# Preparing the weights of two feed-forward layers on VectorE instead of GpSimd, in a two-layer vision tower

## The chip, the cores and the metric

One core of a Trainium2 chip runs the whole program. The metric is the time of one execution in device microseconds (us): the median of several runs, and beside it one profiled execution. Five engines run side by side and meet only through semaphores: TensorE (PE in the rows, its weight loads PEld) multiplies matrices into PSUM, VectorE (DVE) and GpSimd (POOL) do elementwise work, ScalarE (ACT) does activations, and SyncE (SP) issues all DMAs. Each engine runs its own instructions strictly in their written order.

## The reference, cut to what matters

64 images give 64 x 196 tokens of 192 numbers. Four residual blocks follow; `ffn0` and `ffn1` are the ones whose weights the change touches.

```
h = patches @ W_tok.T + b                                  # tokens
h = h + attn0(layernorm(h))                                # linear attention + gated FFN     (phase A)
# ffn0                                                                                        (phase B)
tern(W) = sign(W) * (|W| > quantile(|W|, 0.5)) * mean(|W|)
u = gelu(layernorm(layernorm(h)) @ tern(W1).T + b1)
h = h + layernorm(u) @ tern(W2).T + b2
# attn1: softmax attention over the 64 images, per token                                      (phase C)
h = h + attn1(layernorm(h))
# ffn1                                                                                        (phase C)
q(x, a) = round(clip(x / a, -8, 7))
x1 = gelu(q(layernorm(h), mean(alpha_a1)) @ q(w1, alpha_w1).T * alpha_w1 * mean(alpha_a1) + b1)
x2 = q(clip(x1, -10, 10), mean(alpha_a2)) @ q(w2, alpha_w2).T * alpha_w2 * mean(alpha_a2) + b2
h = h + x2
```

All tensors are float32. `W1`, `w1` are 768 x 192 and `W2`, `w2` 192 x 768: on chip 1152 or 1536 columns of up to 128 partitions each.

## The kernel before

The program has three phases, one after the other, with a barrier of all engines between them: A (tokens, `attn0`), B (`ffn0`) and C (`attn1` and `ffn1` fused). A phase starts by loading the first rows of the residual stream, which the phase before has stored to device memory.

**Phase B** takes 49 couples of 256 tokens through a software pipeline of six stages, written by `pipeline`: each engine's `body` holds, in hand-written order, what that engine does for the couples in flight; the first seven and the last steps are unrolled, the rest is a loop of two steps. For one couple: VectorE takes the layernorm statistics (L1566, L1569), GpSimd computes the scale in seven small operations (L1538 to L1544) and normalises half of the columns (L1546), VectorE the other half (L1576); TensorE transposes (L1435), ScalarE copies with gamma and beta (L1493), TensorE multiplies by W1 (L1420, L1423), ScalarE applies gelu (L1483), VectorE squares and sums (L1638 to L1658), TensorE multiplies by W2 and sums the squares (L1448, L1453), VectorE forms the variance (L1626 to L1629), GpSimd its inverse root (L1529), VectorE writes the new rows (L1646).

The ternary weights are made on chip as `(w > t) - (w < -t)`. The thresholds come from `make_thresholds` on VectorE. `first_weights` (VectorE, L1603 and L1604) does W1 once all twelve DMAs of the list `loads` (W1 in four pieces, the identity, biases, gamma and beta) have landed. `second_weights` on GpSimd (L1514 to L1518) does W2: it stands behind the first couple's normalising, and the second couple's comes behind it. Then ScalarE scales W2 (L1470) and TensorE forms a bias row and column means (L1403, L1407) before the second couple's L1420.

**Phase C** takes 98 tiles of 128 tokens, two tiles to a couple. A tile's attention runs in five stages: statistics (VectorE L2240, L2241), scale (GpSimd L2142, L2143), normalising into `c_y` (VectorE L2262), transposing `c_y` (TensorE L1966), queries and keys (L1904), values (L1896), scores (L1933), row maxima and differences (VectorE L2247, L2254), exponentials, the weighted sum (L2035), projection (L1953). Once per couple the feed-forward network follows: L2004, L1912, gelu on ScalarE, clipping on VectorE (L2231), rounding on GpSimd (L2171, L2172), L1993.

The integer weights of `ffn1` are prepared inside phase C: VectorE inverts the scales (`invert_scales`, L2200 and L2201) before its first tile and derives the small constants after its second (`prepare_ffn`, L2210 to L2225); GpSimd does `quantize` in six steps, multiply (L2129), clip (L2131) and round to bfloat16 (L2133) for w1 and then for w2, one step at the end of each of the tiles 4 to 9:

```
if s0 and isinstance(s0[0], int) and 4 <= s0[0] < 10:
    quantize(s0[0] - 4)
```

Phase C's weights themselves are loaded while phase B runs (`Weights`), so they lie in SBUF well before phase C.

Of the kernel before, what the change touches and what calls it, by code (L numbers as in the profile page):

```python
# [1256 lines left out]
def phase_b(nc, t, src, dst, bank, sem, arrived, stored, quant, weights):  # L1257

    with ExitStack() as ctx:
# [3 lines left out]
        def s(name):  # L1263
# [45 lines left out]
        late_constants = s("late_constants_loaded")  # L1309
        prep_v = Steps(s("prepare_on_vector"))  # L1310
# [191 lines left out]
        def _(pool):  # L1502
# [6 lines left out]
            def second_weights():  # L1509

                prep_p.begin(pool)
                pool.wait_ge(late_constants, 16 * len(late_loads))
                pool.wait_ge(thresholds, 1)
                prep_p.mark(nc.gpsimd.memset(w2_c[:, :, D:D + 1], 1.0))  # L1514
                prep_p.mark(ts(w2_low[:], w2[:], th[:, 5:6], None, ALU.is_lt))
                prep_p.wait(pool)
                prep_p.link(pool, ts(w2[:], w2[:], th[:, 3:4], None, ALU.is_gt))
                tt(w2[:], w2[:], w2_low[:], ALU.subtract).then_inc(w2_ternary, 1)  # L1518

            def body(s0, s1, s2, s3, s4, s5):  # L1520
# [9 lines left out]
                if s0:  # L1530
# [19 lines left out]
                    if isinstance(n, int) and n == 1:  # L1550
                        second_weights()
# [4 lines left out]
        def _(dve):  # L1556
# [63 lines left out]
            def body(s0, s1, s2, s3, s4, s5):  # L1620
# [45 lines left out]
            scale_gamma2()  # L1666
# [3 lines left out]
class Weights:  # L1670

    def __init__(self, nc, t, ctx, sem):
# [18 lines left out]
        self.b2 = sb("b2", [128, D])  # L1691
        self.loaded = sem("c_weights_loaded")
# [723 lines left out]
```

## Time and profile before

| | us |
|---|---|
| median of 3 runs (3087.57 to 3100.16) | 3093.62 |
| the profiled execution, its own time | 3090.89 |
| its span in the profile | 3089.1 |
| TensorE busy | 2889.6 (94%) |
| VectorE busy | 2388.3 (77%) |
| GpSimd busy | 1698.4 (55%) |
| ScalarE busy | 1440.6 (47%) |

Phase B begins at about 1585 us and phase C at about 2105 us of the span. The granted TensorE clock has two levels: 1.00 in the profile is 2.4 GHz, 0.50 is 1.2 GHz. A row of the timeline gives the start, the duration, engine and line, operation, what is written from what, and in square brackets how long the engine stood idle before it and who released it. Matmul ends are modelled, so TensorE's busy share counts time as busy that a faster clock would shorten.

### The profile page before, as it was taken

To read this page: it belongs to the slowest core of one execution; us is meant where nothing else is said; L and a number is where in the kernel's file an instruction comes from. 1 tells how busy PE (TensorE), PEld (TensorE's weight loads), DVE (VectorE), ACT (ScalarE), POOL (GpSimd) and SP (SyncE) were. 2 spreads that over 40 slices of the span, in tenths; PEclk is the share of its full clock that TensorE was granted. 3 is DMA by queue.
4 is the path that set the end of the run, shared out by engine and by line. 5 is a ranking of instruction groups with operands and counts; after the bars stand their busy time and mean duration, and the time that the engine had idled before them with its cause. 6 is when DMAs were issued, how large, how long until landed. Compare 5 with 4: busy or idle time off the path is not lost. (4 is left out here: it accounts for less than half of the span.)

```text
span 3089.1 us, 82819 instructions
## 1 busy us (share of the span) xinstructions
PE 2889.6 (94%) x28414; PEld 2535.0 (82%) x28414; DVE 2388.3 (77%) x6844; ACT 1440.6 (47%) x3595; POOL 1698.4 (55%) x3513
## 2 busy tenths in 40 slices
PE   5899999999999999999869999996999999999996
PEld 4788888888888888888758888886899999999995
DVE  5888888888888877777746666666688888888885
ACT  2434343434343434343423333331566666666664
POOL 4656565656565656565536666663444444444444
PEclk7999999999999999999979999997899999999997
DMA  3111111111111111111032222210011111111110
GB/s 99 37 41 40 38 41 37 45 34 47 32 47 31 47 32 47 31 47 31 14 79 62 61 61 61 61 54 21 24 34 31 33 31 31 33 33 31 33 31 21
DMA packets 254846, 126.75 MB, mean 41 GB/s; under 512 B 139604, under 2 KB 253012, under 8 KB 254676
## 3 DMA queue, kind: packets, MB, share of 16 engines
q1 hardware_dynamic: 254772, 125.80, 16.0%
q8 instruction: 42, 0.69, 0.1%
q14 instruction: 32, 0.26, 0.0%
HBM read 90.26 MB, written 29.04 MB: 39 GB/s over the span
## 5 line engine op out<-in xcount | busy, mean ns | idle before, releaser
L500 PE MATMUL bank<-a_xf_t,a_w_gu 96*128 96x256 f32 x1568 | 374.0, 382 | 0.7 <-ACT a_xf_t L785 0.7
L500 PEld LDWEIGHTS bank<-a_xf_t,a_w_gu 96*128 96x128 f32 x1568 | 288.5, 191 | 45.3 <-ACT a_xf_t L785 0.9
L1483 ACT ACTIVATE b_gelu<-bank,b_b,b_scale 128x256 f32<-128x256 f32 x294 | 139.5, 570 | 291.8 <-PE bank L1423 291.8
L1448 PE MATMUL bank<-b_w_centred,b_gelu 128*128 128x193 f32 x1176 | 208.0, 333 | 27.4 <-DVE b_h_new L1646 14.9
L1448 PEld LDWEIGHTS bank<-b_w_centred,b_gelu 128*128 128x128 f32 x1176 | 194.3, 192 | 38.0 <-ACT b_gelu L1483 19.7
L558 PE MATMUL bank<-a_w_tok,a_pixels 128*128 128x192 f32 x1176 | 204.6, 331 | 11.8 <-DMA a_pixels<-pixels 9.0
L1010 DVE TENSOR_TENSOR a_scores<-bank,a_mask 128x384 f32<-128x384 f32 x392 | 189.5, 545 | 24.3 <-PE bank L512 24.3
L558 PEld LDWEIGHTS bank<-a_w_tok,a_pixels 128*128 128x128 f32 x1176 | 193.5, 193 | 16.9 <-issue 16.8
L705 ACT ACTIVATE a_up_tanh<-bank 128x256 f32<-128x256 f32 x196 | 75.5, 385 | 261.6 <-PE bank L500 261.6
L721 ACT ACTIVATE a_qk_sq<-bank 128x384 f32<-128x384 f32 x98 | 48.1, 491 | 240.3 <-PE bank L520 240.3
L1904 PE MATMUL bank<-c_y_t,c_w_q 96*128 96x128 f32 x1176 | 151.5, 280 | 0.5 <-ACT c_y_t L2080 0.5
L849 POOL TENSOR_TENSOR a_qk_c<-a_qk_n,a_rows_in 128x192 f32<-128x192 f32 x196 | 117.5, 629 | 62.6 <-DVE a_qk_n L1174 62.6
L512 PEld LDWEIGHTS bank<-a_qk_t 16*128 16x128 f32 x2352 | 109.2, 188 | 48.8 <-issue 26.1
L512 PE MATMUL bank<-a_qk_t 16*128 16x128 f32 x2352 | 144.3, 297 | 5.2 <-ACT a_qk_t L792 4.4
L1904 PE MATMUL bank<-c_y_t,c_w_k 96*128 96x128 f32 x1176 | 149.0, 277 | 0.0
L2102 ACT ACTIVATE c_g<-bank,c_cols 128x256 f32<-128x256 f32 x294 | 144.2, 563 | 9.1 <-PE bank L1912 3.5
L1092 DVE TENSOR_TENSOR a_h<-bank,a_b_tok 128x384 f32<-128x384 f32 x49 | 27.3, 557 | 154.9 <-PE bank L558 154.9
L1904 PEld LDWEIGHTS bank<-c_y_t,c_w_k 96*128 96x128 f32 x1176 | 145.9, 194 | 0.0
L2183 POOL TENSOR_TENSOR c_h_new<-c_o,c_f_hb 128x384 f32<-128x384 f32 x49 | 48.7, 994 | 175.1 <-DVE c_o L2308 175.1
L1904 PEld LDWEIGHTS bank<-c_y_t,c_w_q 96*128 96x128 f32 x1176 | 142.8, 196 | 1.1 <-ACT c_y_t L2080 1.0
L1420 PE MATMUL bank<-b_y_t,b_w 128*128 128x256 f32 x588 | 140.7, 389 | 1.1 <-ACT b_y_t L1493 1.1
L2035 PE MATMUL bank<-c_v,c_p_t 128*64 128x34 f32 x2352 | 138.9, 229 | 0.6 <-ACT c_p_t L2087 0.6
(329 smaller groups left out, 8256.5 us busy)
## 6 DMA issues: line engine op xcount, KB each, us to landing
residual<-a_h_new SPq DMA_DIRECT2D x49, 192.0 KB, 2.1
b_h_in<-residual SPq DMA_DIRECT2D x49, 192.0 KB, 2.5
b_h_res<-residual SPq DMA_DIRECT2D x49, 192.0 KB, 2.5
residual<-b_h_new SPq DMA_DIRECT2D x49, 192.0 KB, 2.0
c_h_in<-residual SPq DMA_DIRECT2D x196, 48.0 KB, 2.1
c_h_res<-residual SPq DMA_DIRECT2D x196, 48.0 KB, 2.1
out<-c_h_new SPq DMA_DIRECT2D x196, 48.0 KB, 1.9
a_pixels<-pixels SPq DMA_DIRECT2D x14, 588.0 KB, 4.5
```

The lines of the kernel that those rows point to most:

```text
L500: last = pe.matmul(gu_p[j % 2][:, part * N2:(part + 1) * N2], w_gu[:, k, part, j * 128:(j + 1) * 128], xf_t[:, k, :], start=(k == 0), stop ...
L512: last = pe.matmul(bank[4 + j][:, g * FC:(g + 1) * FC], qk_t[r, p, c, 1, g, :], qk_t[r, p, c, 0, g, :], start=True, stop=True)
L558: last = pe.matmul(tok_p[:, c, :], pixels[:, p, k, c * FC:(c + 1) * FC], w_tok[:, k, :], start=(k == 0), stop=(k == PIX_T - 1))
L705: nc.scalar.activation(up_tanh[:, j, :], gu_p[j % 2][:, 0:N2], ACT.Tanh, scale=0.5)\
L849: last = tt(qk_c[:, c, hs, :], qk_n[:, c, hs, :], rows_in[:, p, c, part * DH:(part + 1) * DH].unsqueeze(1) .broadcast_to([FC, H, DH]), ALU ...
L1010: tt(scores[:, c, j * HG:(j + 1) * HG, :], bank[4 + j][:, 0:HG * FC].rearrange("p (g n) -> p g n", g=HG), mask[:, p, c, :].unsqueeze(1).br ...
L1420: pe.matmul(up_p[j], w1[:, 0, j * 128:(j + 1) * 128], y_t[:, p, 0, :], start=True, stop=False)
L1448: last = pe.matmul(down_p[:, c, :], gelu[:, p, j, c * 128:(c + 1) * 128], w2_c[:, j, :], start=(j == 0), stop=(j == HJ - 1))
L1483: nc.scalar.activation(gelu[:, p, j, :], up_p[j], ACT.Gelu_apprx_tanh, bias=b1[:, j:j + 1], scale=scale[:, 0:1]).then_inc(gelu_ready, 1)
L1904: last = pe.matmul(to[:, g_ * 128:(g_ + 1) * 128], w[:, k, g_, :], y_t[:, p, k, :], start=(k == 0), stop=(k == KT - 1))
L2035: last = pe.matmul(o_p[64 * b:64 * b + 64, pair * 34:(pair + 1) * 34], p_t[:, pair, 64 * b:64 * b + 64], v[:, v_buffer(d, i, 3), b, pair]. ...
L2102: nc.scalar.activation(g[:, p, j, :], up_p[j // 2][:, j % 2 * N2:(j % 2 + 1) * N2], ACT.Gelu, bias=cols[:, 1, j:j + 1], scale=cols[:, 0, j ...
```

## The change

In phase B, a semaphore of its own counts the four DMAs of W1, which are issued in the same order as before, and `first_weights` waits for these four alone. GpSimd's `second_weights` is gone; VectorE's new `second_ternary` does that work with one instruction less, behind the second couple's statistics.

In phase C, GpSimd's `quantize`, and `invert_scales` and `prepare_ffn` on VectorE, are gone. All of it goes to VectorE: the inversions and the small constants into the last three steps of phase B (`invert_second`, `prepare_levels`, `invert_first`), w1's multiplying and clipping in front of phase C's first tile (`quantize_first`), w1's rounding and all of w2 behind the second tile's normalising, where `prepare_ffn` stood (`quantize_second`). The tensors for it are allocated with phase C's weights. The instructions of TensorE, ScalarE and SyncE and their order stay as they are.

```diff
+            for to, of in w1_loads:
+                sp.dma_start(to, of).then_inc(w1_loaded, 16)
             for to, of in loads:
                 sp.dma_start(to, of).then_inc(constants, 16)
...
             def first_weights():
-                dve.wait_ge(constants, 16 * len(loads))
+                dve.wait_ge(w1_loaded, 16 * len(w1_loads))
...
-            def scale_gamma2():
+            def second_ternary():
                 dve.wait_ge(late_constants, 16 * len(late_loads))
+                prep(nc.vector.memset(w2_c[:, :, D:D + 1], 1.0))
                 ts(gb2[:, 0, :], gb2[:, 0, :], scale[:, 1:2], None, ALU.mult).then_inc(thresholds, 1)
+                prep(ts(w2_low[:], w2[:], th[:, 5:6], None, ALU.is_lt))
+                stt(w2[:].rearrange("p a b -> p (a b)"), w2[:].rearrange("p a b -> p (a b)"), th[:, 3:4],
+                    w2_low[:].rearrange("p a b -> p (a b)"), ALU.is_gt, ALU.subtract).then_inc(w2_ternary, 1)
...
+            def invert_second():
+                dve.wait_ge(W.loaded, 16 * len(W.loads))
+                nc.vector.reciprocal(W.inv_w2[:], W.alpha_w2[:]).then_inc(W.inverted, 1)
+                dve.wait_ge(W.inverted, 1)
...
+                of_w.link(dve, nc.vector.tensor_reduce(means[:, 0:1], W.alpha_a1[:], X, ALU.add))
+                of_w.link(dve, ts(means[:, 0:1], means[:, 0:1], 1.0 / D, None, ALU.mult))
+            def prepare_levels():
+                of_w.link(dve, nc.vector.tensor_reduce(means[:, 1:2], W.alpha_a2[:], X, ALU.add))
...
+                nc.vector.tensor_copy(W.ident_h[:], W.ident[:]).then_inc(W.prepped, 1)
+            def invert_first():
+                nc.vector.reciprocal(W.inv_w1[:], W.alpha_w1[:]).then_inc(W.inverted, 1)
...
                     tt(square_sum[:], squares[:, 0, :], squares[:, 2, :], ALU.add).then_inc(squared, 1)
...
+                if s0 and isinstance(s0[0], int) and s0[0] == 2:
+                    second_ternary()
+                if s3 and isinstance(s3[0], int) and s3[0] == COUPLES - 2:
+                    invert_second()
+                if s3 and isinstance(s3[0], int) and s3[0] == COUPLES - 1:
+                    prepare_levels()
+                if s3 and isinstance(s3[0], int) and s3[0] == COUPLES:
+                    invert_first()
...
             normalise(1, 0)
-            scale_gamma2()
             pipeline(dve, COUPLES, 6, body)
...
-                    if s0 and isinstance(s0[0], int) and 4 <= s0[0] < 10:
-                        quantize(s0[0] - 4)
...
+            def quantize_first():
+                prep_v.begin(dve)
+                dve.wait_ge(W.inverted, 2)
+                prep_v.link(dve, tt(w1[:], w1[:], inv_w1[:].unsqueeze(1).broadcast_to([KP, KT, HID]), ALU.mult))
+                prep_v.link(dve, ts(w1[:], w1[:], QN, QP, ALU.max, ALU.min))
+            def quantize_second():
+                ts(q1[:], w1[:], ROUND, -ROUND, ALU.add, ALU.add).then_inc(weights_ready, 1)
+                prep_v.link(dve, tt(w2[:], w2[:], inv_w2[:].unsqueeze(1).broadcast_to([128, HJ, D]), ALU.mult))
+                prep_v.link(dve, ts(w2[:], w2[:], QN, QP, ALU.max, ALU.min))
+                ts(q2[:], w2[:], ROUND, -ROUND, ALU.add, ALU.add).then_inc(weights_ready, 1)
...
                         if isinstance(n, int) and n == 2:
-                            prepare_ffn()
+                            quantize_second()
...
+            quantize_first()
             scale_bias()
-            invert_scales()
             pipeline(dve, COUPLES, 6, body)
```

Where instructions move, in each engine's program order (`ISA` rows are semaphore instructions; line numbers are those of the kernel that the rows come from):

GpSimd at phase B's start, before, from the first couple's normalising (`b_y`) to the second couple's scale (`b_r`):

```order
L1546 TENSOR_SCALAR b_y<-b_h_in,b_mv,b_r 128x128 x2
L80 ISA
L1514 MEMSET b_w2_centred 128x6
L1515 TENSOR_SCALAR b_w2_low<-b_w2,b_thresholds 128x1152
L1517 TENSOR_SCALAR b_w2<-b_w2,b_thresholds 128x1152
L1518 TENSOR_TENSOR b_w2<-b_w2,b_w2_low 128x1152
L80 ISA
L1538 TENSOR_TENSOR b_r<-b_mv,b_eps 128x2
L1539 TENSOR_TENSOR b_r<-b_r,b_power 128x2
```

and with the change:

```order
L1540 TENSOR_SCALAR b_y<-b_h_in,b_mv,b_r 128x128 x2
L80 ISA
L1532 TENSOR_TENSOR b_r<-b_mv,b_eps 128x2
L1533 TENSOR_TENSOR b_r<-b_r,b_power 128x2
L1534 TENSOR_TENSOR b_r<-b_r 128x2
```

The four operations on W2 (`b_w2`) between the two couples are gone. They stand on VectorE, behind the second couple's statistics (`b_stats`, `b_mv`) and ahead of its normalising; the order of VectorE there, with the change:

```order
L1558 BN_STATS b_stats<-b_h_in 128x6 x2
L1561 BN_AGGR b_mv<-b_stats 128x2 x2
L1602 MEMSET b_w2_centred 128x6
L1603 TENSOR_SCALAR b_gb2<-b_gb2,b_scale 128x6
L1604 TENSOR_SCALAR b_w2_low<-b_w2,b_thresholds 128x1152
L1605 SCALAR_TENSOR_TENSOR b_w2<-b_w2,b_thresholds,b_w2_low 128x1152
L1568 TENSOR_SCALAR b_y<-b_h_in,b_mv,b_r 128x128 x2
```

Before, its place held only the gamma scaling, which stood one step earlier:

```order
L1610 TENSOR_SCALAR b_gb2<-b_gb2,b_scale 128x6
L80 ISA
L1566 BN_STATS b_stats<-b_h_in 128x6 x2
L1569 BN_AGGR b_mv<-b_stats 128x2 x2
L1576 TENSOR_SCALAR b_y<-b_h_in,b_mv,b_r 128x128 x2
```

GpSimd in phase C, before, around the scales (`c_r`) of tiles 5 and 6; the operations on `c_w1` are steps of `quantize`:

```order
L2142 TENSOR_TENSOR c_r<-c_mv,c_eps 128x1
L2143 TENSOR_TENSOR c_r<-c_r,c_power 128x1
L2150 TENSOR_TENSOR c_h_b<-c_h_res,c_b_out 128x192
L80 ISA
L2131 TENSOR_SCALAR c_w1<-c_w1 96x1536
L80 ISA
L2142 TENSOR_TENSOR c_r<-c_mv,c_eps 128x1
L2143 TENSOR_TENSOR c_r<-c_r,c_power 128x1
L2150 TENSOR_TENSOR c_h_b<-c_h_res,c_b_out 128x192
L80 ISA
L2133 TENSOR_SCALAR c_q1<-c_w1 96x1536
L80 ISA
```

and with the change:

```order
L2168 TENSOR_TENSOR c_r<-c_mv,c_eps 128x1
L2169 TENSOR_TENSOR c_r<-c_r,c_power 128x1
L2176 TENSOR_TENSOR c_h_b<-c_h_res,c_b_out 128x192
L80 ISA
L2168 TENSOR_TENSOR c_r<-c_mv,c_eps 128x1
L2169 TENSOR_TENSOR c_r<-c_r,c_power 128x1
L2176 TENSOR_TENSOR c_h_b<-c_h_res,c_b_out 128x192
L80 ISA
```

Only the tiles' own small operations are left. VectorE from its last work in phase B to its first in phase C, before (`c_b_qk` is the attention's bias, `c_stats` the first tile's statistics):

```order
L1626 TENSOR_SCALAR b_mean2<-bank7 128x2
L1627 TENSOR_TENSOR b_mean2<-b_mean2 128x2
L1628 SCALAR_TENSOR_TENSOR b_var2<-bank7,b_mean2 128x2
L1629 TENSOR_SCALAR b_var2<-b_var2 128x2
L1646 SCALAR_TENSOR_TENSOR b_h_new<-bank7,b_r2,b_h_b2 128x192 x2
L1259 UNCONDITIONAL_BRANCH
L2189 UNCONDITIONAL_BRANCH
L2195 TENSOR_SCALAR c_b_qk<-c_b_qk 128x3
L2200 RECIPROCAL c_inv_w1<-c_alpha_w1 96x768
L2201 RECIPROCAL c_inv_w2<-c_alpha_w2 128x192
L80 ISA
L2240 BN_STATS c_stats<-c_h_in 128x6
```

and with the change:

```order
L1640 RECIPROCAL c_inv_w1<-c_alpha_w1 96x768
L80 ISA
L1656 TENSOR_SCALAR b_mean2<-bank7 128x2
L1657 TENSOR_TENSOR b_mean2<-b_mean2 128x2
L1658 SCALAR_TENSOR_TENSOR b_var2<-bank7,b_mean2 128x2
L1659 TENSOR_SCALAR b_var2<-b_var2 128x2
L1676 SCALAR_TENSOR_TENSOR b_h_new<-bank7,b_r2,b_h_b2 128x192 x2
L1259 UNCONDITIONAL_BRANCH
L2213 UNCONDITIONAL_BRANCH
L80 ISA
L2225 TENSOR_TENSOR c_w1<-c_w1,c_inv_w1 96x1536
L2226 TENSOR_SCALAR c_w1<-c_w1 96x1536
```

The long reciprocal of w1's scales has moved into phase B, ahead of the last couple's variance; in its place in phase C stand the multiplying and the clipping of w1, still ahead of the bias and the first statistics.

## Rows read from the trace of the kernel before

**Rows 1.** Two stretches: busy us (count) of PE, PEld, DVE, ACT, POOL; PEclk; DMA; GB/s.
```profile
2150.00:2200.00 50.00, 46.81 (x606) 43.28 (x604) 36.01 (x99) 19.34 (x44) 22.86 (x26) 0.77 0.08 18
2400.00:2800.00 400.00, 400.00 (x6071) 375.21 (x6070) 325.83 (x1059) 266.69 (x560) 190.29 (x303) 1.00 0.13 32
```

**Rows 2.** TensorE's waits, 2100 to 2220 us: total us, times, longest.
```profile
PE bank L1966 <- DVE c_y L2262: 27.9, 6, 15.7
```

**Rows 3.** VectorE's timeline, phase C, normalising: start, us, line, [idle before <-releaser].
```profile
2142.96 4.88 DVE L2262 TENSOR_SCALAR c_y<-c_h_in,c_mv,c_r 128x192 f32<-128x192 f32 x1
...
2206.13 0.64 DVE L2262 TENSOR_SCALAR c_y<-c_h_in,c_mv,c_r 128x192 f32<-128x192 f32 x1 [4.43 <-POOL c_r L2143]
```

**Rows 4.** GpSimd's timeline, phase C: the weights' preparation.
```profile
2142.36 5.37 POOL L2131 TENSOR_SCALAR c_w<-c_w 96x1536 f32<-96x1536 f32 x1
...
2168.02 2.63 POOL L2129 TENSOR_TENSOR c_w<-c_w,c_inv_w 128x1152 f32<-128x1152 f32 x1
...
2201.18 4.12 POOL L2133 TENSOR_SCALAR c_q<-c_w 128x1152 bf16<-128x1152 f32 x1
```

**Rows 5.** TensorE's timeline, phase C: score products, one down projection.
```profile
2129.11 1.10 PE L1933 MATMUL bank<-c_k_t,c_q_t 32*64 32x64 f32 x48
...
2214.68 1.10 PE L1933 MATMUL bank<-c_k_t,c_q_t 32*64 32x64 f32 x48
...
2222.35 1.10 PE L1933 MATMUL bank<-c_k_t,c_q_t 32*64 32x64 f32 x48
...
2227.84 1.15 PE L1993 MATMUL bank<-c_q,c_hq 128*128 128x192 bf16 x12
...
2233.17 1.10 PE L1933 MATMUL bank<-c_k_t,c_q_t 32*64 32x64 f32 x48
```

**Rows 6.** VectorE's timeline at phase B's start.
```profile
1593.89 1.02 DVE L1603 TENSOR_SCALAR b_w_low<-b_w,b_thresholds 128x1536 f32<-128x1536 f32 x1 [5.42 <-DMA b_gb<-ln_b]
1594.94 1.82 DVE L1604 SCALAR_TENSOR_TENSOR b_w<-b_w,b_thresholds,b_w_low 128x1536 f32<-128x1536 f32 x1
...
1599.44 0.62 DVE L1566 BATCH_NORM_STATS2 b_stats<-b_h_in 128x6 f32<-128x192 f32 x2 [1.35 <-DMA b_h_in<-residual]
...
1611.71 0.60 DVE L1576 TENSOR_SCALAR b_y<-b_h_in,b_mv,b_r 128x128 f32<-128x128 f32 x2 [11.37 <-POOL b_y L1546]
```

**Rows 7.** GpSimd's timeline at phase B's start.
```profile
1597.97 3.21 POOL L1515 TENSOR_SCALAR b_w_low<-b_w,b_thresholds 128x1152 f32<-128x1152 f32 x1
...
1607.13 0.20 POOL L1538 TENSOR_TENSOR b_r<-b_mv,b_eps 128x2 f32<-128x2 f32 x1
...
1610.10 1.58 POOL L1546 TENSOR_SCALAR b_y<-b_h_in,b_mv,b_r 128x128 f32<-128x128 f32 x2
```

**Rows 8.** TensorE's timeline at phase B's start.
```profile
1612.37 1.12 PE L1435 MATMUL bank<-b_ident,b_y 128*128 128x128 f32 x4 [6.68 <-DVE b_y L1576]
```

**Rows 9.** VectorE's timeline at phase B's end.
```profile
2080.40 1.76 DVE L1638 TENSOR_TENSOR b_squares<-b_gelu 128x1536 f32<-128x1536 f32 x1
...
2088.30 0.16 DVE L1626 TENSOR_SCALAR b_mean<-bank 128x2 f32<-128x2 f32 x1 [2.35 <-PE bank L1453]
...
2099.78 0.16 DVE L1626 TENSOR_SCALAR b_mean<-bank 128x2 f32<-128x2 f32 x1 [5.16 <-PE bank L1453]
```

**Rows 10.** GpSimd's timeline, phase B's end and phase C's start.
```profile
2080.47 2.25 POOL L1529 TENSOR_TENSOR b_r<-b_var,b_power 128x2 f32<-128x2 f32 x1 [3.88 <-DVE b_var L1629]
...
2105.18 1.46 POOL L2116 MEMSET c_v<- 128x1632 f32 x1
```

**Rows 11.** VectorE's timeline at phase C's start.
```profile
2107.28 4.94 DVE L2200 RECIPROCAL c_inv_w<-c_alpha_w 96x768 f32<-96x768 f32 x1
...
2113.36 0.30 DVE L2240 BATCH_NORM_STATS2 c_stats<-c_h_in 128x6 f32<-128x192 f32 x1
...
2117.28 0.95 DVE L2211 TENSOR_REDUCE c_means<-c_alpha_a 128x1 f32<-128x768 f32 x1
...
2120.87 0.23 DVE L2225 CAST c_ident_h<-c_ident 128x128 bf16<-128x128 f32 x1
```

More of the change, by code:

```diff
@@ L1309, in phase_b @@
         late_constants = s("late_constants_loaded")
+        w1_loaded = s("w1_loaded")
         prep_v = Steps(s("prepare_on_vector"))
@@ L1342, in phase_b @@
         dst_t = dst.rearrange("i n d -> (i n) d").rearrange("(t c p) d -> t p c d", p=128, c=2)
-        loads = [
+        w1_loads = [
             (w1[0:KP, 0], t["f_w1"][:, 0]), (w1[KP:128, 0], t["f_w1"][0:128 - KP, 1]),
             (w1[0:KB, 1], t["f_w1"][128 - KP:KP, 1]), (w1[KB:128, 1], t["f_w1"][128 - KP:KP, 1]),
+        ]
+        loads = [
             (ident[:], t["ident"]),
@@ L1507, in _ @@
             prep_p.wait(pool)
[L1509 to L1518, printed above, removed]
             def body(s0, s1, s2, s3, s4, s5):
@@ L1549, in body @@
                     last.then_inc(r_ready, 1)
-                    if isinstance(n, int) and n == 1:
-                        second_weights()
             pipeline(pool, COUPLES, 6, body)
@@ new lines, in _ @@
+            W, of_w = weights, weights.steps
+            def invert_second():
+                dve.wait_ge(W.loaded, 16 * len(W.loads))
+                nc.vector.reciprocal(W.inv_w2[:], W.alpha_w2[:]).then_inc(W.inverted, 1)
+                dve.wait_ge(W.inverted, 1)
+                of_w.begin(dve)
+                means = W.means
+                of_w.link(dve, nc.vector.tensor_reduce(means[:, 0:1], W.alpha_a1[:], X, ALU.add))
+                of_w.link(dve, ts(means[:, 0:1], means[:, 0:1], 1.0 / D, None, ALU.mult))
@@ L1691, in __init__ @@
         self.b2 = sb("b2", [128, D])
+        self.inv_w1 = sb("inv_w1", [KP, HID])
+        self.inv_w2 = sb("inv_w2", [128, D])
+        self.means = sb("means", [128, 4])
+        self.levels = sb("levels", [128, 3])
+        self.inv_a1 = sb("inv_a1", [128, 2])
+        self.ident_h = sb("ident_h", [128, 128], BF16)
+        self.steps = Steps(sem("c_weights_steps_on_vector"))
+        self.inverted = sem("c_weight_scales_inverted")
+        self.prepped = sem("c_weights_prepared")
         self.loaded = sem("c_weights_loaded")
@@ L2095, in body @@
                         if isinstance(n, int) and n == 1:
[L2096 removed]
+                            act.wait_ge(W.prepped, 1)
                         if not (isinstance(n, int) and n <= 2):
@@ L2121, in _ @@
             pool.wait_ge(v_preset, 2)
-            def quantize(step):
-                prep_p.begin(pool)
-                w, q, scale, shape = ((w1, q1, inv_w1, [KP, KT, HID]), (w2, q2, inv_w2, [128, HJ, D]))[step // 3]
-                if step % 3 == 0:
-                    pool.wait_ge(inverted, 1)
-                    prep_p.link(pool, tt(w[:], w[:], scale[:].unsqueeze(1).broadcast_to(shape), ALU.mult))
-                elif step % 3 == 1:
-                    prep_p.link(pool, ts(w[:], w[:], QN, QP, ALU.max, ALU.min))
-                else:
-                    ts(q[:], w[:], ROUND, -ROUND, ALU.add, ALU.add).then_inc(weights_ready, 1)
             def body(*d):
```

47 lines of the change are left out of this document (14 added, 33 removed).

## The prediction

> **What bounds the kernel now.** I read busy time by stretch first. In phase C's loop TensorE works without a gap at the full clock, 400.00 of 400 us, while VectorE and GpSimd have room; in the 50 us around phase C's first couples it shows 46.81 us of work, but at a mean granted clock of 0.77 [rows 1]. So TensorE sets the time, and what can be won lies where it waits or runs at the lower level: the starts of B and C, which are the places that the change touches.
>
> The list of TensorE's waits then says who is late in phase C: from 2100 to 2220 us nearly all of it is for `c_y`, VectorE's normalising, 27.9 us in six waits, 15.7 of them before the first tile; the other five make 12.2 [rows 2]. VectorE's timeline shows why. `c_y` of tile 5 took 4.88 us, where a later one took 0.64 [rows 3]. It began at 2142.96 and ended at 2147.84; GpSimd's clipping of w1 had begun at 2142.36 and ended at 2147.73 [rows 4]. VectorE's instruction stood still until GpSimd's was over. Four tiles show this (4, 5, 6 and 8, with 2.12, 4.88, 4.82 and 4.15 us). Tile 7 does not: GpSimd's step there starts at 2168.02, after that tile's `c_y`. The sixth step takes another way: it holds GpSimd from 2201.18 for 4.12 us [rows 4], and `c_y` waits 4.43 us for a scale queued behind it [rows 3].
>
> The timeline of score products tells what all this costs, clock included. From tile 2's scores to tile 9's, seven intervals, pass 2214.68 - 2129.11 = 85.57 us; behind them a plain interval takes 2222.35 - 2214.68 = 7.67 us and one with the feed-forward network 2233.17 - 2222.35 = 10.82 us [rows 5].
>
> At phase B's start TensorE stands 6.68 us before the second couple's transposes, waiting for VectorE [rows 8], which waits 11.37 us for GpSimd's `b_y` [rows 6]. GpSimd had the second couple's chain queued behind the work on W2 and started it at 1607.13 only [rows 7], though the statistics began at 1599.44 [rows 6].
>
> **The change, part by part.** *Phase C, GpSimd's six steps go.* With nothing holding VectorE, the seven intervals should run at the later pace: five plain ones, one with the feed-forward network but without a down projection yet (10.82 - 1.15 = 9.67 [rows 5]) and one whole: 5 x 7.67 + 9.67 + 10.82 = 58.84 us, a gain of 85.57 - 58.84 = **26.7 us**. The ends: if the waits go but the low clock stays, only 12.2 us come back [rows 2]. I take 26.7, because the stretch later on has neither waits nor the low level [rows 1].
>
> The work itself appears on VectorE behind tile 2's normalising: one rounding of 1536 columns (1.02 us by the tensor_scalar of that size [rows 6]), a product of 1152 columns (1.76 us at 1536 [rows 9], so 1.3) and two tensor_scalars of 1152 (0.77 each), 3.9 us. It takes the place of `prepare_ffn`, which runs there from before 2117.28 to 2121.10 [rows 11], 3.8 us from its second reduction on. I count nothing. The cover is that the same time was already taken there; if GpSimd's operations held it up, it would cost their length, but GpSimd has no work then.
>
> *Phase C's start.* Before, both reciprocals, 6.08 us from 2107.28, stand ahead of the first statistics at 2113.36 [rows 11]. Now a product and a clip of 1536 columns do: 1.76 + 1.02 and two short waits, 2.9 us [rows 6, 9]. They need nothing that is late, so they can begin as the phase opens, when GpSimd's memset starts at 2105.18 [rows 10]; they end near 2108.1, the bias takes 0.2, and statistics start at 2108.3 to 2108.5. Gain **4.9 us**. The bounds are 5.1, and 2.1 if VectorE's clip has to wait for the memsets and they for the product (2.8 us more, of which memset 1.46 [rows 10]). I take the high end: the first rows' DMA, issued at the same 2105, has to land meanwhile in any case.
>
> *Phase B's end.* VectorE waits 2.35 us for TensorE at the last couple but one and 5.16 us at the last [rows 9], and a like 2.3 us one couple earlier. The short reciprocal (6.08 - 4.94 = 1.1 us) with a reduction and a scaling of single columns, some 1.9 us, fits in the earliest; the long one, 4.94 us [rows 11], just fits in 5.16. The thirteen small ones of `prepare_levels` do not: before, they took from 2117.28 to 2121.10 [rows 11] with one scaling more, so 3.6 us chained; six now go without a wait between, which I estimate at 3.4. 3.4 - 2.35 puts the variance of couple 48 late by **1.05 us** (0.65 to 1.3). Behind it GpSimd's inverse root, VectorE's `b_h_new` and TensorE's last down projection all stand, so this is a loss on the path.
>
> *Phase B's start.* W1 needs no longer wait for eight small loads; VectorE waited 5.42 us for the last of them [rows 6]. I count no gain for it by itself: TensorE's transposes still need the identity and ScalarE gamma, on the same count as before, and the second couple's chain sets the time. That chain can now start when the second couple's statistics are made: 1599.44 + 0.62 and the short aggregation, 1600.4 [rows 6]. On GpSimd it takes 4.55 us (1607.13 to 1611.68 [rows 7]). Undisturbed, `b_y` would be there at 1604.9, 6.8 us before 1611.71. But VectorE now prepares W2 at that moment: 0.77 us and 1.37 us (1.02 and 1.82 at 1536 columns [rows 6], times three quarters). A GpSimd operation beside such a VectorE one waits: an inverse root begun at 2080.47 took 2.25 us, until 0.56 us after the end of a product of 1.76 us begun at 2080.40 [rows 9, 10]. I therefore count the chain later by the whole 2.14 us and take **4.6 us**, the low end of 4.6 to 6.8. What is late next is not W2: it is ternary at 1603, four microseconds before GpSimd had begun the second chain. TensorE's first product ended at 1605.69 (1612.37 - 6.68 [rows 8]) and moves earlier rather than later, so it is through at 1607.8.
>
> A rule of the Trainium skill says the same: by SBUF — State Buffer, section "Who interferes with whom", a VectorE instruction with two SBUF inputs, or a tensor_scalar in its two-port mode, and a GpSimd instruction that reads SBUF shut each other out for a whole instruction, whoever starts first. By that rule this term is 4.6; without it, 6.8.
>
> The sum: 26.7 + 4.9 - 1.05 + 4.6 = 35.15 us. From the profiled execution's own 3090.89 us (span 3089.1) that leaves 3055.7; the runs' median, 3093.62, lies 2.7 above that execution, within their spread of 12.6. I forecast **3056 us**.
>
> **The rivals.** *Only the idle time returns.* The clock falls to the low level in phase C's first tiles for another reason than the gaps, and stays low: 12.2 instead of 26.7, so 3090.9 - 20.65 = 3070 us. For it: several low stretches lie close together. Against: none lies in the loop, where TensorE does not wait [rows 1].
>
> *The shutting out changes sides.* VectorE's new instructions hold GpSimd, and it them: phase C's start gives 2.1, and the 3.9 us behind tile 2 delay that tile's keys in full: 3055.7 + 2.8 + 3.9 = 3062 us. For it: the stretched inverse root [rows 10]. Against: GpSimd has nothing to do at tile 2. The Trainium skill warns in this sense: Perfetto Trace Analysis, "Optimizing Scalar/DVE Operations", says that moving operations between these two engines might not help, because they share an SBUF port.
>
> *The change does not do what it says.* If `c_y` was slow through GpSimd's everyday operations, the tiles keep their waits: 8.45 us won, 3082 us. Against: each long one ends within 0.2 us of a `quantize` step.
>
> *Slower.* The loops settle in another rhythm of VectorE and GpSimd, because the tiles enter them in other phases, and TensorE gets a wait in every couple. It outweighs the gain from 35.15/90 = 0.39 us per couple on, over some 90 couples of B and C; at 0.6 us per couple the time is 3110 us. For it: in the loop, too, the two engines wait for each other. Against: phase C's loop has no TensorE wait in 400 us [rows 1], directly behind a most uneven start.
>
> **How the numbers follow.** Forecast 0.77, only the idle time 0.09, sides changed 0.06, no effect on the tiles 0.04, slower 0.04. A change of 0.5%, 15 us, is about what a measurement of this kernel can tell from none. The first three are faster by more, 0.92 together; the fourth, 3082, is within it, 0.04; the last is slower, 0.04. The best bounds (6.8, 5.1, -0.65, 26.7) give 38 us, 3053, and runs scatter by some 6 us around a median; the range goes from 3046 to 3071, which takes in the second and third case.
>
> **What would show it.** `c_y` never above about 1 us in the first ten tiles; scores of tile 2 to tile 9 in about 59 us; the granted clock at 1.00 from the first tile's scores on; the first statistics of phase C some 3 us after its opening; the last down projection of phase B about 1 us later behind the one before; the second couple's transposes near 1608. It would be wrong if the low clock stays in phase C's first tiles, or if TensorE shows a new wait in a loop.

## The result, and the profile after

The changed kernel takes **3054.64 us** (median of 4 runs, 3052.04 to 3059.32) where the kernel before takes 3092.03 (4 runs): a ratio of 0.9878, 95% interval 0.9853 to 0.9903, so 1.2% less. The profiled execution took 3059.32 us, with a span of 3057.5.

The span can be cut at events that both kernels have. Each cut is the start of a row in the timelines, and each number is the difference of two starts:

| stretch | before | after | change | predicted |
|---|---|---|---|---|
| start to the first thresholds of phase B | 1585.12 | 1588.32 | +3.20 | 0 |
| to the second couple's first product (`b_y_t` by `b_w`) | 33.83 | 26.30 | -7.53 | -4.6 |
| to the sums of squares of couple 48 | 468.74 | 468.52 | -0.22 | 0 |
| to phase C's opening (memset of `c_v`) | 17.49 | 17.68 | +0.19 | +1.05 |
| to TensorE's first transposes of `c_y` | 10.15 | 5.01 | -5.14 | -4.9 |
| to tile 2's scores | 13.78 | 17.14 | +3.36 | 0 |
| to tile 9's scores | 85.57 | 58.65 | -26.92 | -26.7 |
| to the end | 874.42 | 875.88 | +1.46 | 0 |
| sum | 3089.10 | 3057.50 | -31.60 | -35.15 |

Nothing was changed in the first and the last stretch. In the fourteen profiled executions of this study the first ends between 1585.08 and 1591.08 us and the last takes 874.16 to 875.96, so their +3.20 and +1.46 are scatter; without these two stretches the change is -36.26.

**Phase C's tiles.** The two stretches of [rows 1] in the changed kernel, the first as far behind phase C's opening as there (busy us and count of PE, PEld, DVE, ACT, POOL; PEclk; DMA; GB/s), and the only large TensorE wait between 2095 and 2220 us:

```profile
2145.64:2195.64 50.00, 50.00 (x771) 47.32 (x772) 40.08 (x135) 30.98 (x69) 21.23 (x38) 1.00 0.11 28
2400.00:2800.00 400.00, 400.00 (x6033) 374.56 (x6031) 324.09 (x1057) 269.78 (x564) 187.21 (x301) 1.00 0.13 32
```

```profile
PE bank L2004 <- DVE c_y L2270: 10.7, 2, 10.5
```

The 50 us around the first couples now show 50.00 us of work at a clock of 1.00, where [rows 1] had 46.81 at 0.77. Of the six waits of 27.9 us in [rows 2], two of 10.7 us are left, 10.5 of them ahead of the first tile. VectorE's normalising of two tiles, and TensorE's score products of tiles 1, 2 and 9:

```profile
2141.23 0.37 DVE L2270 TENSOR_SCALAR c_y<-c_h_in,c_mv,c_r 128x192 f32<-128x192 f32 x1
...
2174.57 0.64 DVE L2270 TENSOR_SCALAR c_y<-c_h_in,c_mv,c_r 128x192 f32<-128x192 f32 x1 [0.33 <-POOL c_r L2169]
```

```profile
2115.02 1.75 PE L1971 MATMUL bank<-c_k_t,c_q_t 32*64 32x64 f32 x48
...
2122.97 1.10 PE L1971 MATMUL bank<-c_k_t,c_q_t 32*64 32x64 f32 x48
...
2181.62 1.10 PE L1971 MATMUL bank<-c_k_t,c_q_t 32*64 32x64 f32 x48
```

No `c_y` of the first ten tiles takes more than 0.64 us ([rows 3] had 4.88). Tile 2 to tile 9 pass in 2181.62 - 2122.97 = 58.65 us.

**Phase C's start.** GpSimd's memset, which marks the opening, then VectorE, then TensorE:

```profile
2100.82 1.46 POOL L2154 MEMSET c_v<- 128x1632 f32 x1
```

```profile
2100.89 1.75 DVE L2225 TENSOR_TENSOR c_w<-c_w,c_inv_w 96x1536 f32<-96x1536 f32 x1 [3.19 <-PEq L184]
2102.68 0.95 DVE L2226 TENSOR_SCALAR c_w<-c_w 96x1536 f32<-96x1536 f32 x1
...
2103.79 0.36 DVE L2248 BATCH_NORM_STATS2 c_stats<-c_h_in 128x6 f32<-128x192 f32 x1
...
2110.45 0.76 DVE L2233 TENSOR_SCALAR c_q<-c_w 128x1152 bf16<-128x1152 f32 x1
...
2112.53 0.61 DVE L2295 TENSOR_SCALAR c_k_t<-bank,c_b_qk 128x128 f32<-128x128 f32 x2 [1.32 <-PE bank L1942]
```

```profile
2105.83 0.63 PE L2004 MATMUL bank<-c_ident,c_y 128*96 128x128 f32 x2 [10.54 <-DVE c_y L2270]
```

The two operations on w1 run at once and unheld; first statistics come 2.97 us behind the opening, where it was 2113.36 - 2105.18 = 8.18 [rows 10, 11]. VectorE's last operation on w2 ends at 2111.2 and then waits 1.32 us for TensorE: the work behind tile 2 is covered here, with TensorE at the low level. In `warm_c_half` below, with TensorE at the high level there, the first tile's scores wait 0.24 us for VectorE. But tile 1's scores took 1.75 us, the low level. Two stretches of that time (PE busy, PEclk, DMA, GB/s) show when the level rose, at about 2120.9:

```profile
2117.83:2119.83 2.00, 2.00 (x11) 0.50 0.00 0
2119.83:2121.83 2.00, 2.00 (x15) 0.73 0.23 58
```

**Phase B's start**: VectorE, GpSimd, TensorE.

```profile
1602.83 0.62 DVE L1558 BATCH_NORM_STATS2 b_stats<-b_h_in 128x6 f32<-128x192 f32 x2 [3.59 <-DMA b_h_in<-residual]
...
1603.94 0.81 DVE L1604 TENSOR_SCALAR b_w_low<-b_w,b_thresholds 128x1152 f32<-128x1152 f32 x1
...
1604.79 1.42 DVE L1605 SCALAR_TENSOR_TENSOR b_w<-b_w,b_thresholds,b_w_low 128x1152 f32<-128x1152 f32 x1
...
1609.56 0.60 DVE L1568 TENSOR_SCALAR b_y<-b_h_in,b_mv,b_r 128x128 f32<-128x128 f32 x2 [3.35 <-POOL b_y L1540]
```

```profile
1595.45 3.15 POOL L1540 TENSOR_SCALAR b_y<-b_h_in,b_mv,b_r 128x128 f32<-128x128 f32 x2
...
1604.09 1.23 POOL L1533 TENSOR_TENSOR b_r<-b_r,b_power 128x2 f32<-128x2 f32 x1
...
1605.40 0.86 POOL L1534 TENSOR_TENSOR b_r<-b_r 128x2 f32<-128x2 f32 x1
...
1607.95 1.57 POOL L1540 TENSOR_SCALAR b_y<-b_h_in,b_mv,b_r 128x128 f32<-128x128 f32 x2
```

```profile
1610.22 0.66 PE L1440 MATMUL bank<-b_ident,b_y 128*128 128x128 f32 x4 [2.40 <-DVE b_y L1568]
...
1610.71 2.12 PE L1408 MATMUL bank<-b_w,b_beta 128*128 128x192 f32 x12
```

The second couple's transposes follow the thresholds by 21.90 us, before by 27.25. GpSimd's chain met the work on W2 twice: L1533 took 1.23 us, L1534 0.86, where the same lines for the first couple took 0.70 and 0.19. It also met the work on W1, which now begins 5.95 us behind the thresholds instead of 8.77 [rows 6]: for the first couple L1538 took 0.95 us instead of 0.19 and the normalising L1540 3.15 us, where [rows 7] have 1.58 for the same operation. That couple's transposes still come 10.97 us behind the thresholds instead of 12.21. TensorE waited 2.40 us instead of the 6.68 of [rows 8], and kept the high level: transposes 0.66 us, before 1.12 [rows 8], and the bias row 2.12, before 3.88:

```profile
1613.28 3.88 PE L1403 MATMUL bank<-b_w,b_beta 128*128 128x192 f32 x12
```

**Phase B's end** on VectorE:

```profile
2081.32 0.94 DVE L1623 TENSOR_REDUCE c_means<-c_alpha_a 128x1 f32<-128x768 f32 x1
...
2084.08 0.15 DVE L1656 TENSOR_SCALAR b_mean<-bank 128x2 f32<-128x2 f32 x1
...
2090.31 4.95 DVE L1640 RECIPROCAL c_inv_w<-c_alpha_w 96x768 f32<-96x768 f32 x1
...
2095.40 0.16 DVE L1656 TENSOR_SCALAR b_mean<-bank 128x2 f32<-128x2 f32 x1
```

`prepare_levels` runs from 2081.32 to 2084.17, 2.85 us. The reciprocal ends at 2095.26, TensorE's last sums at 2095.29, and the last variance begins at 2095.40. In a second execution of the same kernel (`after_again` below) it was otherwise: TensorE was through at 2092.28, and the variance waited for the reciprocal until 2093.19.

### The profile page after: what moved, and what is told of

Its sections match the earlier page's. It is cut to its first block and busy times, and to the rows that moved or that the text cites. A ratio compares the mean times of both kernels' runs of the same rounds, so it can differ in the third digit from the quotient of the medians.

```text
span 3057.5 us, 82811 instructions
## 1 busy us (share of the span) xinstructions
PE 2878.4 (94%) x28414; PEld 2526.5 (83%) x28414; DVE 2380.8 (78%) x6853; ACT 1438.2 (47%) x3595; POOL 1664.3 (54%) x3503
## 5 line engine op out<-in xcount | busy, mean ns | idle before, releaser
L652 PE MATMUL bank<-a_w_down,a_gated 128*128 128x192 f32 x784 | 135.8, 327 | 1.5 <-DVE a_gated L1003 1.4
```

Of the source, the lines that this page charges most:

```text
L652: last = pe.matmul(down_p[:, c, :], gated[:, j, c * FC:(c + 1) * FC], w_down[:, j, :], start=(j == 0), stop=(j == GJ - 1))
```

## The experiments

All comparisons are ratios to the kernel before on the same chip, with 95% intervals; they differ from the quotients of the medians by up to 0.06%. The stretches are those of the table above.

| kernel | median us | ratio | B's start | B's end | to first transposes | to tile 2 | tiles 2 to 9 |
|---|---|---|---|---|---|---|---|
| before | 3093.01 | 1 | 33.83 | 17.49 | 10.15 | 13.78 | 85.57 |
| b_only | 3086.44 | 0.9981 (0.9972 to 0.9990) | 25.90 | 16.33 | 10.16 | 13.31 | 81.03 |
| w1_first | 3092.62 | 1.0002 (0.9992 to 1.0012) | 34.97 | 16.09 | 10.15 | 13.06 | 91.13 |
| c_only | 3066.62 | 0.9919 (0.9905 to 0.9932) | 33.73 | 17.83 | 5.01 | 17.22 | 58.65 |
| split | 3073.69 | 0.9943 (0.9929 to 0.9956) | 33.69 | 17.68 | 10.16 | 13.86 | 65.42 |
| v_place | 3067.80 | 0.9923 (0.9909 to 0.9936) | 32.94 | 16.94 | 10.17 | 13.49 | 59.08 |
| dead_ops | 3080.11 | 0.9966 (0.9955 to 0.9977) | 26.01 | 17.64 | 5.02 | 17.11 | 80.32 |
| after_again | 3052.70 | 0.9878 (0.9864 to 0.9893) | 25.39 | 17.42 | 5.01 | 13.75 | 58.67 |
| warm_c | 3057.22 | 0.9889 (0.9875 to 0.9903) | 26.61 | 22.01 | 8.25 | 10.91 | 58.65 |
| warm_bc | 3058.24 | 0.9895 (0.9880 to 0.9909) | 26.16 | 22.35 | 8.25 | 10.91 | 58.67 |
| warm_c_half | 3050.14 | 0.9867 (0.9851 to 0.9882) | 27.81 | 17.40 | 6.05 | 10.90 | 58.65 |
| warm_bc_half | 3050.06 | 0.9865 (0.9850 to 0.9880) | 26.28 | 17.41 | 7.63 | 10.90 | 58.65 |
| warm_split | 3054.79 | 0.9867 (0.9851 to 0.9884) | 25.02 | 15.61 | 5.01 | 16.75 | 58.66 |

The row of before has the median beside `b_only`, `c_only`, `split` and `v_place` (15 runs); beside the others it was 3090.98 to 3095.13. The theory throughout: a long GpSimd instruction that reads and writes SBUF holds VectorE's `c_y` until it is over, and the gap that this makes on TensorE lets the clock fall. The rival: GpSimd's amount of work, its order and its waits cost the time.

**The two halves.** `b_only` is the kernel before with the diff's lines of phase B's start; `c_only` is the changed kernel without them.

> The kernel before with phase B's part of the change alone (W1's own semaphore, W2's ternary on VectorE). By the prediction's term 4.6 us, so 3087; by the stages of the changed kernel's trace 7.5 us between the thresholds and the second couple's first product, so 3084 to 3085. Rival: phase B's start is hidden by something later, then no change, 3092. Phase C's tiles must keep their waits: scores of tile 2 to tile 9 in 85 to 86 us.

> The changed kernel with phase B's start as it was before (GpSimd prepares W2, one semaphore for all loads). By the prediction's terms 26.7 + 4.9 - 1.05 = 30.5 us, so 3061 to 3062; by the stages of the changed kernel's trace 26.9 + 5.2 - 0.2 - 3.4 = 28.5 us, so 3063 to 3064. If the parts help each other, the two parts run alone do not add up to the whole of 37 us.

The halves give 0.9981 and 0.9919. Phase B's start gained 33.83 - 25.90 = 7.93 us in `b_only`, 3087 being the prediction's reckoning and 3084 to 3085 the trace's; the measured 3086.44 cannot tell these apart. `c_only` came out 2.6 us above the trace's upper figure, which already had a long stretch to tile 2 in it, as `c_only` showed again (17.22). The two gains add to 1.00% where the whole gave 1.22%. The profiles of `c_only` and `after_again` lie 3063.2 - 3050.6 = 12.6 us apart in span, 8.34 of it in B's start and 3.47 in the stretch to tile 2. The first is about what `b_only` gained there (7.93), and the second comes in some executions and not in others, as shown below. `b_only`'s own runs, whose tiles still collide, spread from 3077.61 to 3090.97. So it is not shown that the two parts help each other.

**W1's own semaphore alone** (`w1_first`):

```diff
-                dve.wait_ge(constants, 16 * len(loads))
+                dve.wait_ge(w1_loaded, 16 * len(w1_loads))
```

> The kernel before with the first edit of phase B alone: W1's four DMAs have a semaphore of their own and VectorE waits for these; GpSimd keeps W2. The prediction counts no gain for it: from the thresholds to the second couple's first product 33.8 us as before, 3090 to 3094. Rival (the first couple's chain and with it all behind it starts earlier): up to 5.4 us less there, 3086 to 3088.

No change, 1.0002, as predicted. VectorE, then GpSimd:

```profile
1592.25 1.02 DVE L1608 TENSOR_SCALAR b_w_low<-b_w,b_thresholds 128x1536 f32<-128x1536 f32 x1 [2.71 <-DMA b_w<-f_w]
...
1613.54 0.60 DVE L1581 TENSOR_SCALAR b_y<-b_h_in,b_mv,b_r 128x128 f32<-128x128 f32 x2 [11.82 <-POOL b_y L1551]
```

```profile
1599.72 0.11 POOL L1519 MEMSET b_w_centred<- 128x6 f32 x1 [3.86 <-DMA b_b<-ffn_b]
...
1608.96 0.20 POOL L1543 TENSOR_TENSOR b_r<-b_mv,b_eps 128x2 f32<-128x2 f32 x1
```

W1 is begun at 1592.25, 6.12 us behind the thresholds instead of 8.77 [rows 6], and the first couple's transposes come 1.8 us earlier (10.42 us behind the thresholds, before 12.21), though GpSimd's normalising of that couple, now beside the work on W1, took 3.30 us instead of 1.58. But GpSimd's work on W2 waits for its own loads until 1599.72 and holds the second couple's chain until 1608.96. The second couple's first product comes no earlier, 34.97 us behind the thresholds where it was 33.83.

**Shorter instructions on GpSimd** (`split`), all else as before; the diff shows the clip, and the product and the rounding are cut alike:

```diff
-    prep_p.link(pool, ts(w[:], w[:], QN, QP, ALU.max, ALU.min))
+    for k, c in cuts:                 # 192 columns each
+        last = ts(w[:, k, c], w[:, k, c], QN, QP, ALU.max, ALU.min)
```

> The kernel before, each of GpSimd's six steps cut into pieces of 192 columns (eight for w1, six for w2); nothing moves to another engine or place. Theory (VectorE stands still until GpSimd's instruction is over): c_y waits for one piece of about 0.7 us at most, no c_y above about 1.2 us, and the clock comes back with the gaps; scores of tile 2 to tile 9 in about 64 to 70 us, 3070 to 3077. Rival (GpSimd's amount of work in front of the tiles' scales is what costs): nothing is won, 85 us and 3092 or more, since pieces take longer than a whole.

The theory's 64 to 70 us and 3070 to 3077 came: 65.42 us, 3073.69. VectorE at tiles 6 and 10, then GpSimd's clip of w1:

```profile
2148.65 0.61 DVE L2271 TENSOR_SCALAR c_y<-c_h_in,c_mv,c_r 128x192 f32<-128x192 f32 x1
...
2186.93 0.64 DVE L2271 TENSOR_SCALAR c_y<-c_h_in,c_mv,c_r 128x192 f32<-128x192 f32 x1 [5.28 <-POOL c_r L2152]
```

```profile
2140.37 7.20 POOL L2136 TENSOR_SCALAR c_w<-c_w 96x192 f32<-96x192 f32 x8
```

GpSimd works longer (7.20 us for a clip that took 5.37 in [rows 4]) and VectorE is held less: its longest `c_y` is 0.64 us. So the amount of GpSimd's work is not what cost the time. What is left, 65.42 - 58.65 = 6.8 us, lies in one interval, from tile 8's scores to tile 9's (17.59 us, in the changed kernel 10.82), and is the other mechanism of [rows 3]: the sixth step stands ahead of a tile's scale, and `c_y` waits 5.28 us for that scale.

**VectorE in GpSimd's places** (`v_place`): the six steps stay at tiles 4 to 9.

```diff
-                    if s0 and isinstance(s0[0], int) and 4 <= s0[0] < 10:      # GpSimd
-                        quantize(s0[0] - 4)
+                        if isinstance(n, int) and 4 <= n < 10:                 # VectorE, behind normalise
+                            quantize(n - 4)
```

> The kernel before, the six steps given to VectorE at the tiles 4 to 9 where GpSimd had them, behind each tile's normalising; phase B, the inversions and the small constants stay as before. Theory: one step of 0.8 to 1.8 us fits in VectorE's idle time of a tile, scores of tile 2 to tile 9 in 59 to 61 us, 3065 to 3067. Rival (the place matters, extra work in a tile delays its normalising on whichever engine it is): the gain stays under 13 us, 3079 or more.

59.08 us and 3067.80. The engine alone gives 26.5 of the 26.9 us; the place of the work gives phase C's start and little else.

**The GpSimd instructions put back, without use** (`dead_ops`):

```diff
+                    if s0 and isinstance(s0[0], int) and 4 <= s0[0] < 10:
+                        spare(s0[0] - 4)       # product or clip over w1 or w2, read by nobody
```

> The changed kernel, with six operations on GpSimd put back at the end of the tiles 4 to 9: same shapes as quantize (one product and two clips on w1, the same on w2), over weights that nothing reads any more, so that no engine waits for their result. Theory (a long GpSimd instruction holds VectorE's normalising, and the idle time brings the low clock): c_y of 2 to 5 us again in three or four of these tiles, scores of tile 2 to tile 9 in 78 to 88 us, time 3074 to 3084. Rival (what held the tiles before was the order of the weights' preparation, its semaphores or its results): no loss, 59 us and 3055.

The tiles take 80.32 us again, the time is 3080.11, 27 us above `after_again`. VectorE's `c_y` of tile 5, and GpSimd:

```profile
2135.10 4.88 DVE L2283 TENSOR_SCALAR c_y<-c_h_in,c_mv,c_r 128x192 f32<-128x192 f32 x1
```

```profile
2134.49 5.37 POOL L2170 TENSOR_SCALAR c_w<-c_w 96x1536 f32<-96x1536 f32 x1
```

`c_y` ends at 2139.98, 0.12 us behind the GpSimd clip that began ahead of it. Nobody reads that clip's result, so neither data nor semaphores join the two. This is what the Trainium skill, SBUF — State Buffer, section "Who interferes with whom", says of a VectorE instruction in its two-port mode and GpSimd; the 4.88 us agree. That `c_y` runs in that mode no run shows.

**The low level in phase C's first tiles.** The run of the changed kernel once more:

> The changed kernel once more, unchanged, to have its time on the same chip as the next three: 3054 to 3056 us. Its trace should again show the low granted clock from phase C's first transposes until about 15 us behind them, with the first tile's scores at 1.75 us; if that was an accident of one execution, the scores take 1.10.

3052.70, below the 3054 to 3056 expected, and here the first tile's scores took 1.10 us. The level rose at about 2110.2, 6.6 us behind the first transposes (2103.57), not 15:

```profile
2109.57:2111.57 2.00, 2.00 (x22) 0.84 0.00 0
```

`c_only` and `dead_ops` had the long form, 17.22 and 17.11 us. So the 3.36 us of the first table come in some executions and not in others. They may be more than chance: of the four executions with the new start and no unread products (10.5 to 11.3 us of idle time on TensorE) three had the long form, of the five with the old start (15.7 us) none, 13.06 to 13.86. Why the shorter pause more often has the longer low level stays open.

Then the idle time itself was filled, with products that nobody reads:

```diff
             pipeline(pe, COUPLES, 6, body)                     # phase B
+            for _ in range(20):
+                pe.matmul(bank[0][:, 0:256], w1[:, 0, 0:128], w1[:, 0, 0:256], start=True, stop=True)
...
             pe.wait_ge(weights.loaded, 16 * len(weights.loads))   # phase C
+            for _ in range(19):
+                pe.matmul(bank[7][:, 0:256], alpha_w1[:, 0:128], alpha_w1[:, 0:256], start=True, stop=True)
```

> The changed kernel, with matrix products on TensorE that nobody reads: 20 at the end of phase B and 19 at the start of phase C (256 columns each, about 0.23 us at the high level by the W1 product's row), where TensorE stands idle for 10.5 us. Theory (the low level in phase C's first tiles comes from that idle time): the granted clock is 1.00 from the first transposes on, first transposes to tile 2's scores in 11 to 13 us instead of 17.1, time 3049 to 3051. Rival (the level is low there for another reason): the products themselves run at the low level, 0.46 us each, delay the first transposes by up to 4 us, and the time is 3055 to 3060.

> As the run before it, and 18 more such products ahead of the last couple's down projection in phase B, where TensorE waits 4.4 us for VectorE. Theory: that down projection takes 4.1 us as in the loop instead of 6.87, a further 2.7 us, time 3046 to 3048. Rival: the products are still running when VectorE is ready, or run at the low level, and nothing or less is won: 3050 to 3054.

```profile
2094.11 8.88 PE L1464 MATMUL bank<-b_w 128*128 128x256 f32 x40
...
2112.20 0.39 PE L2008 MATMUL bank<-c_ident,c_y 128*96 128x128 f32 x2
...
2123.11 1.10 PE L1975 MATMUL bank<-c_k_t,c_q_t 32*64 32x64 f32 x48
```

First transposes to tile 2's scores took 10.91 us, at 1.00 all the way: the theory is right on the clock. The time was not, 3057.22, through an error in the sizes: each product is two records of 0.22 us, so 20 of them last 8.88 us and hold back phase C's opening and then the first transposes. `warm_bc` erred alike ahead of the last down projection, which took 4.10 us instead of the changed kernel's 6.87 and 5.85 but began later. With half the numbers:

> The changed kernel with 10 unread products at the end of phase B and 10 at the start of phase C. In the run with 20 and 19 each product was two records of 0.22 us, so 0.44 us and not the 0.23 that was reckoned; 10 then take 4.4 us in gaps of 5.4 and 4.9 us. Theory (the level falls in the idle time, and the sizes alone spoilt the longer version): phase C opens when it does in the changed kernel, and first transposes to tile 2's scores take about 10.9 us as in the longer version, instead of 13.8 to 17.1: 3 to 6 us less than the changed kernel, 3048 to 3051. Rival (products that nobody reads cost elsewhere what they give, or the clock needs the gap filled entirely): 3053 to 3056.

> The same with 9 more unread products, 4.0 us, in the 4.4 us ahead of the last couple's down projection in phase B. Theory: that projection takes 4.1 us as it did in the longer version, instead of 5.9 to 7.0, and begins when it did in the changed kernel: a further 1.8 to 2.8 us, 3046 to 3049. Rival: no gain over the run before, 3048 to 3051.

```profile
2098.80 6.24 PE L1930 MATMUL bank<-c_alpha_w 96*128 96x256 f32 x20 [2.04 <-PEq L184]
2104.88 0.38 PE L2008 MATMUL bank<-c_ident,c_y 128*96 128x128 f32 x2
...
2115.78 1.10 PE L1975 MATMUL bank<-c_k_t,c_q_t 32*64 32x64 f32 x48
```

`warm_c_half` has the two stretches of phase C's start in 6.05 + 10.90 = 16.95 us, the changed kernel in 22.15 and 18.76. Its 3050.14 (3049.30 to 3051.23) lies below all four runs of `after_again`; by ratio the intervals overlap. The level was not kept up, though: the ten products took 6.24 us instead of the 4.4 expected, so the low level now fell on products that nobody reads, and they held the first transposes back by 1.04 us. `warm_bc_half` won nothing more, the rival's figure. VectorE and TensorE there:

```profile
2091.00 4.94 DVE L1645 RECIPROCAL c_inv_w<-c_alpha_w 96x768 f32<-96x768 f32 x1
...
2095.86 0.09 DVE L1661 TENSOR_SCALAR b_mean<-bank 128x2 f32<-128x2 f32 x1
```

```profile
2092.78 0.50 PE L1461 MATMUL bank<-ones,b_square_sum 128*128 128x1 f32 x4
...
2101.20 7.82 PE L1933 MATMUL bank<-c_alpha_w 96*128 96x256 f32 x20 [3.49 <-PEq L184]
```

TensorE was through at 2093.28, but the last variance waited for the reciprocal, until 2095.86: the cover that the prediction had reckoned with was gone. And the ten products ahead of phase C's first transposes took 7.82 us there and put these off to 7.63 us behind the opening.

So the last run cuts that reciprocal in two:

```diff
-                    invert_first()
+                    invert_first(slice(0, 340))
+                if s4 and isinstance(s4[0], int) and s4[0] == COUPLES:
+                    invert_first(slice(340, HID))
```

> The changed kernel with unread products on TensorE, 9 ahead of the last couple's down projection, 10 at the end of phase B and 7 at the start of phase C, and with the long reciprocal cut in two: 340 of its 768 columns (about 2.2 us) where it stands, the other 428 (about 2.8 us) behind the last couple's new rows, where VectorE otherwise waits 3.2 us for phase C. Theory (in the run with 9, 10 and 10 products the quicker down projection won nothing because the reciprocal of 4.94 us then held the last variance, and the ten products at C's start ended after c_y): last two sums of squares to C's opening in 15.0 us instead of 17.4, opening to first transposes in about 5.1, first transposes to tile 2's scores in 10.9; 3046 to 3048. Rival (the rest of phase B's end is set by something else, such as the stores): 17.4 us stay and the time is 3049 to 3051.

Phase B's end fell to 15.61 us, most of the way to the 15.0 expected; VectorE's second part ends at 2100.03, and the opening follows it. The gain was lost right behind, and 3054.79 is above both what was expected (3046 to 3048) and the rival's figure. VectorE, TensorE, and the clock in three stretches of 2 us:

```profile
2097.22 2.81 DVE L1645 RECIPROCAL c_inv_w<-c_alpha_w 96x428 f32<-96x428 f32 x1
...
2101.09 1.75 DVE L2234 TENSOR_TENSOR c_w<-c_w,c_inv_w 96x1536 f32<-96x1536 f32 x1 [1.06 <-PEq L184]
```

```profile
2106.03 0.40 PE L2013 MATMUL bank<-c_ident,c_y 128*96 128x128 f32 x2 [1.78 <-DVE c_y L2279]
...
2114.99 1.75 PE L1980 MATMUL bank<-c_k_t,c_q_t 32*64 32x64 f32 x48
```

```profile
2104.03:2106.03 2.00, 0.22 (x2) 1.00 0.10 25
2106.03:2108.03 2.00, 1.46 (x7) 0.71 0.17 43
2108.03:2110.03 2.00, 2.00 (x11) 0.50 0.21 55
```

Seven products end 1.78 us ahead of the first transposes, and the level, still 1.00 in that pause, falls within a microsecond of their start and stays low for 14 us: 16.75 us to tile 2's scores. With ten products the level fell and rose again inside them, TensorE ran straight into its transposes, and these were at the high level. That only the pause differs is not certain, since the level moves at other times in each execution; how long a pause is safe stays open.

## Why the prediction was right, and where it was not

*Phase C's tiles, 26.7 us:* measured 26.92, and by the mechanism given. `split` and `dead_ops` show that the length of a GpSimd instruction is what VectorE waits for, `v_place` that the engine is what counts. What the one trace of before could not show: the same stretch took 81.03 us in `b_only` and 91.13 in `w1_first`, by how the steps fell against `c_y`; the term is 22 to 32 us from one start to another.

*Phase C's start, 4.9 us:* measured 5.14 to the first transposes; the memsets neither held VectorE nor were held. From the opening to tile 2's scores, however, it was 23.93 us before and 22.15 after, so that 1.78 us were left in the profiled execution, by the next point.

*The clock "at 1.00 from the first tile's scores on":* this failed in the profiled execution, where the level stayed low for some 15 us and took 3.36 us back. The sum had no term for it. `after_again` had 13.75 us, as before, and `warm_c` 10.91, so between 2.8 and 6.2 us of low clock still lie there.

*Phase B's end, 1.05 us lost:* mis-sized, 0.19 measured. `prepare_levels` took 2.85 us instead of 3.4, so the variance of couple 48 followed that of couple 47 only 0.33 us later than before: instructions without a wait between them began some 0.07 us apart (2082.69, 2082.76, 2082.82). That the long reciprocal just fits held in the profiled execution; in `after_again` it kept the last variance waiting for some 0.8 us, in `warm_bc_half` for 2.5.

*Phase B's start, 4.6 us:* mis-sized, 7.53 measured. Of it 5.35 is the chain: GpSimd was held for 1.16 us (5.71 us for the second couple's chain instead of 4.55), not for the whole 2.14 us of VectorE's work, since it meets each of the two instructions part-way and gets in between them. The other 2.18 us are the clock, which no term had: the transposes and the bias row run at the high level after the shorter pause; the column means took 2.12 us in both kernels. That W1's semaphore gives nothing by itself was right. `quantize_second` behind tile 2 cost nothing while TensorE was at the low level, as said, and 0.24 us in `warm_c_half`, where the unread products had also put off tile 2's normalising.

*The rivals.* That only the idle time returns is refuted in the tiles, and came true in small for tile 1. The shutting out did change sides at phase B's start: 1.16 us of it in the second couple's chain, and 2.33 us in the first couple's (0.76 in L1538, 1.57 in L1540), which the prediction did not reckon with. At phase C's start and behind tile 2 it did not. The warning of the Trainium skill, Perfetto Trace Analysis, "Optimizing Scalar/DVE Operations", that moving work between these two engines might not help, holds for that much of this case. The move paid all the same: VectorE does a clip of 1536 columns in 0.95 us (L2226 above) where GpSimd took 5.37 [rows 4]. The loops kept their rhythm: 468.74 and 468.52 us in B, 874.42 and 875.88 in C, which is within the scatter.

In the profiled execution the errors cancelled: 2.9 and 0.9 us gained beyond the forecast in phase B against 3.4 us of low clock in phase C. That 3056 came so close to 3054.64 is in part luck.

## What to carry to other kernels

Look for short VectorE instructions that take ten times their usual length and end with a GpSimd instruction: the cure is to shorten or move that instruction, even where it is off every chain of waits. A gap on TensorE cost its length and then, in most of these runs, a stretch at the low level, so a term for a removed wait needs one for the clock behind it. Work that fits exactly into another engine's wait is free only until that wait gets shorter.

## What was not expected of the hardware

Cut into eight pieces, GpSimd's clip of 1536 columns took 7.20 us instead of 5.37, 0.23 us more for each piece. TensorE's low level outlasts the pause ahead of it: it stayed for 14 to 15 us of nearly gapless work in four profiled executions (to tile 2: 16.75 to 17.22 us), and for 6.6 us in another execution of the changed kernel.
